# Order of the weight loads and rotation of a pipelined step in an attention and LoRA kernel

## The diff under test

The loads of the weights, their rounding and their splits are taken out of the front of step 0 and put between the items of steps 0 to 4, in the order in which TensorE uses them. The step lists of GpSimd, ScalarE, VectorE and TensorE start at another item of the cycle (items that stood at the end of step T stand at the start of step T+1, with their tile number changed to match), and some items change places. The copies of the transposed probabilities of groups 2 and 3 go from VectorE to ScalarE, the copy of the tails goes the other way. Some items get other PSUM banks, with the waits of `freed` to match. The loops of the DMA queue run 3 steps further, for the stores stand 12 steps behind in place of 9 and the shifted values 7 in place of 5. The amount of arithmetic and of bytes is the same.

```diff
--- before.py
+++ after.py
@@ -134,11 +134,11 @@
         ob = sb("ob", [P, 2, DIM])
 
         ps = ctx.enter_context(nc.psum_tensor("ps", [P, BANKS, BANK], F32))
-        B_XT, B_KV, B_KT, B_TL = 0, 2, 6, 1
-        B_Q, B_QT = (5, 7), (7, 4)
-        B_S = ((5, 7), (1, 6), (3, 2), (0, 4))
-        B_PT = (7, 5, 3, 1)
-        B_O, B_HT, B_FFN, B_TGT = 4, 5, 6, 7
+        B_XT, B_KV, B_KT, B_TL = 3, 2, 6, 1
+        B_Q, B_QT = (5, 7), (0, 4)
+        B_S = ((5, 7), (1, 6), (0, 2), (3, 4))
+        B_PT = (0, 5, 5, 1)
+        B_O, B_HT, B_FFN, B_TGT = 4, 7, 6, 3
 
 
         B_Y = 0
@@ -225,20 +225,23 @@
                             sp.dma_start(v_skew[0:P - own, (T + 1) % DEEP, m], v_own[own:P, T % DEEP]).then_inc(s_vs[(T + 1) % DEEP], 16)
 
             def step(T):
+                skew_values(T - 7)
+                store(T - 12)
                 if T == 0:
+                    load_weight(0)
+                    load_norm_weights()
+                    load_weight(1)
+                    load_weight(6)
+                if T == 1:
+                    load_weight(3)
                     load_weight(2)
-                    load_norm_weights()
+                if T == 2:
                     load_weight(5)
-                    load_weight(0)
+                if T == 4:
                     load_weight(4)
-                    load_weight(6)
-                    load_weight(3)
-                    load_weight(1)
-                store(T - 9)
-                skew_values(T - 5)
                 load_x(T)
 
-            for T in range(0, TILES + 9):
+            for T in range(0, TILES + 12):
                 step(T)
 
             for n in range(2):
@@ -315,21 +318,21 @@
             zero_probs()
 
             def step(T):
+                norm_tails(T - 3, 2)
+                q_power(T - 1, 0)
+                norm_q(T - 1, 0)
+                norm_probs(T - 2, 1)
+                k_power(T - 1)
+                q_power(T - 1, 1)
+                norm_q(T - 1, 1)
                 norm_probs(T - 2, 2)
                 norm_probs(T - 2, 3)
+                norm_tails(T - 2, 3)
+                norm_tails(T - 2, 0)
                 norm_tails(T - 2, 1)
+                norm_probs(T - 2, 0)
                 x_rstd_power(T)
                 h_rstd_power(T - 5)
-                norm_probs(T - 2, 0)
-                norm_tails(T - 2, 2)
-                q_power(T, 0)
-                norm_tails(T - 2, 3)
-                norm_tails(T - 2, 0)
-                norm_q(T, 0)
-                norm_probs(T - 1, 1)
-                k_power(T)
-                q_power(T, 1)
-                norm_q(T, 1)
 
             for T in range(0, TILES + 5):
                 step(T)
@@ -459,36 +462,40 @@
                     nc.scalar.activation(tgT_h[:, T % 2], ps[:, B_TGT, 0:P], ACT.Copy).then_inc(s_tth, 1)
 
             def step(T):
-                if T == 0:
-                    high_weights(6)
+                if T == 2:
                     high_weights(4)
-                    high_weights(1)
-                    high_weights(0)
-                    high_weights(2)
-                    high_weights(5)
-                    high_weights(3)
-                high_y(T - 4, 0)
-                copy_q(T - 1, 0)
-                store_kT(T - 2)
+                copy_q(T - 1, 1)
+                store_qT(T - 2, 1)
                 square_q(T - 1, 1)
-                store_qT(T - 2, 1)
-                copy_q(T - 1, 1)
                 store_probs(T - 3, 1)
                 exps(T - 2, 1)
                 exps(T - 2, 2)
                 gate_exp(T - 6)
+                store_probs(T - 3, 3)
                 square_k(T - 1)
+                store_probs(T - 3, 0)
+                if T == 0:
+                    high_weights(1)
+                    high_weights(0)
+                    high_weights(6)
+                    high_weights(3)
                 high_x(T)
-                store_probs(T - 3, 0)
-                store_tails(T - 3)
+                store_probs(T - 3, 2)
+                high_h(T - 5)
                 store_v(T - 1)
                 high_tg(T - 6)
-                high_h(T - 5)
+                if T == 1:
+                    high_weights(5)
+                store_qT(T - 1, 0)
                 exps(T - 2, 3)
-                store_qT(T - 1, 0)
                 exps(T - 2, 0)
+                if T == 0:
+                    high_weights(2)
                 square_q(T, 0)
                 high_y(T - 3, 1)
+                high_y(T - 3, 0)
+                copy_q(T, 0)
+                store_kT(T - 1)
 
             for T in range(0, TILES + 6):
                 step(T)
@@ -706,52 +713,57 @@
                 nc.vector.tensor_scalar(qk_w[:], nw[:, 0:1], nw[:, 1:2], -float(HD) ** -0.5, ALU.mult, ALU.mult).then_inc(s_nw, 1)
 
             def step(T):
+                gate_share(T - 7)
+                h_var_eps(T - 6)
+                low_x(T - 1)
+                gate_t(T - 7)
+                store_tails(T - 4)
+                low_tg(T - 7)
+                low_h(T - 6)
+                inverse(T - 3, 2)
+                if T == 1:
+                    low_lora_weights()
+                eps_squares(T - 1)
+                norm_k(T - 2)
+                if T == 1:
+                    low_weights(3)
+                x_var_eps(T - 1)
+                add_x1(T - 7)
+                add_x(T - 5)
+                if T == 3:
+                    low_o_weights(0)
+                inverse(T - 3, 3)
+                h_statistics(T - 5)
+                inverse(T - 3, 0)
+                if T == 1:
+                    low_weights(2)
+                if T == 2:
+                    low_o_weights(1)
+                sum_q(T - 1, 0)
+                low_y(T - 4, 1)
+                low_y(T - 4, 0)
                 if T == 0:
-                    low_o_weights(0)
-                    low_weights(3)
+                    low_weights(1)
                     low_weights(0)
-                    low_lora_weights()
-                    low_weights(4)
-                    low_weights(1)
-                    low_weights(2)
-                    low_o_weights(1)
                     set_masks()
                     norm_weights_product()
-                mask_and_max(T - 3, 2)
-                mask_and_max(T - 3, 3)
-                mask_and_max(T - 3, 0)
-                gate_max(T - 7)
-                gate_max_normed(T - 7)
-                store_probs(T - 4, 3)
-                inverse(T - 3, 1)
-                centre_h(T - 6)
-                gate_inverse(T - 7)
-                sum_q(T - 2, 1)
-                sum_k(T - 2)
-                gate_share(T - 7)
-                x_var_eps(T - 1)
-                low_x(T - 1)
-                gate_t(T - 7)
+                if T == 3:
+                    low_weights(4)
                 x_statistics(T)
-                store_probs(T - 4, 2)
-                inverse(T - 3, 2)
-                low_tg(T - 7)
-                low_h(T - 6)
-                norm_k(T - 2)
-                add_x1(T - 7)
-                add_x(T - 5)
-                h_statistics(T - 5)
+                mask_and_max(T - 2, 1)
+                mask_and_max(T - 2, 2)
                 x_mean_and_var(T)
-                inverse(T - 3, 3)
                 h_mean_and_var(T - 5)
-                inverse(T - 3, 0)
-                low_y(T - 4, 1)
-                low_y(T - 4, 0)
-                h_var_eps(T - 5)
-                eps_squares(T - 1)
-                sum_q(T - 1, 0)
                 centre_x(T)
-                mask_and_max(T - 2, 1)
+                mask_and_max(T - 2, 3)
+                gate_max(T - 6)
+                gate_max_normed(T - 6)
+                mask_and_max(T - 2, 0)
+                centre_h(T - 5)
+                inverse(T - 2, 1)
+                sum_q(T - 1, 1)
+                sum_k(T - 1)
+                gate_inverse(T - 6)
 
             for T in range(0, TILES + 7):
                 step(T)
...
@@ TensorE: step(T), the order of the items alone (the waits of freed follow the banks) @@
+                    transpose_probs(T - 3, 1)
+                    scores(T - 2, 1)
                     scores(T - 2, 2)
                     scores(T - 2, 3)
                     scores(T - 2, 0)
                     project_ffn(T - 6)
                     transpose_probs(T - 3, 3)
+                    transpose_probs(T - 3, 0)
                     project_kv(T - 1)
                     project_out(T - 4, 0)
                     transpose_x(T)
-                    transpose_probs(T - 3, 0)
+                    transpose_h(T - 5)
+                    transpose_probs(T - 3, 2)
                     transpose_tails(T - 3)
-                    transpose_probs(T - 3, 2)
-                    transpose_h(T - 5)
+                    transpose_q(T - 1, 0)
                     transpose_tg(T - 6)
                     project_out(T - 4, 1)
                     add_lora(T - 6)
-                    transpose_q(T - 1, 0)
```

(58 more changed lines are left out.)

## The program it belongs to

```python
# x: (32, 512, 256); H=16 heads, KV=4, HD=64, window 128; E=8 experts of rank 16; all float32
x = x + attn(layernorm(x))
x = x + ffn(layernorm(x))

def attn(x):
    q, k, v = x @ wq.T, x @ wk.T, x @ wv.T            # split into heads of 64
    q, k = rmsnorm(q, q_norm_w), rmsnorm(k, k_norm_w) # per head
    scores = q k^T / 8, masked to (i >= j) & (i - j < 128)
    return (softmax(scores) @ v) @ wo.T               # 4 q heads share one kv head

def ffn(x):
    gate = softmax(x @ gate_w.T)
    t = einsum("nh,erh->ner", x, lora_U)
    return x @ weight.T + einsum("ne,eor,ner->no", gate, lora_V, t) / 16
```

## The kernel as it stood

| what | before |
|---|---|
| time, median of 3 runs | 339.1 us (338.41 to 339.25) |
| the profiled execution's own time | 339.4 us |
| its span in the profile | 337.5 us (cores 334.7 to 337.5) |
| TensorE (PE) busy | 290.0 us, 86% |
| ScalarE (ACT) busy | 236.0 us, 70% |
| VectorE (DVE) busy | 215.2 us, 64% |
| GpSimd (POOL) busy | 210.7 us, 62% |
| granted TensorE clock, core means | 0.985 to 0.988 |
| HBM read, written | 5.25 MB, 2.10 MB |

### Profiler output for the unedited kernel

One profiled execution on the slowest core, in us unless ns is written; L12 is line 12 of the kernel. 1 busy time (PEld: TensorE's weight loads), 2 busy tenths in 40 slices (PEclk: granted clock), 3 DMA queues, 4 the chain that ended last, 5 costly groups with the idle time before them and its releaser, 6 DMA issues.

```text
span 337.5 us, 9128 instructions; the slowest of 8 cores (334.7 to 337.5 us)
## 1 busy us (share of the span) xinstructions
PE 290.0 (86%) x2848; PEld 254.1 (75%) x2848; DVE 215.2 (64%) x1026; ACT 236.0 (70%) x824; POOL 210.7 (62%) x253
## 2 busy tenths in 40 slices
PE   0001989999999999999999999999999999898863
PEld 0001767778889889898989898989898989798742
DVE  0047366594848586877767695959584948585552
ACT  1150489987887787887878787878877787885210
POOL 4000479979596849596867676767686777825000
PEclk9999999999999999999999999999999999999995
DMA  7800011101000101011010102020101010101000
GB/s 191 247 13 0 1 49 48 49 2 34 2 2 1 48 19 45 20 34 34 20 30 20 47 2 64 2 63 3 34 2 47 3 51 0 50 2 34 16 17 32
DMA packets 11568, 11.62 MB, mean 34 GB/s; under 512 B 1664, under 2 KB 10752, under 8 KB 11520
## 3 DMA queue, kind: packets, MB, share of 16 engines
q1 hardware_dynamic: 11520, 11.03, 11.4%
HBM read 5.25 MB, written 2.10 MB: 22 GB/s over the span
## 4 chain that ended last, share of the span: by engine, by line
PE 77%; DVE 7%; issue 5%; ACT 3%; DMA 3%; POOL 2%; SPq 2%; DVEq 0%; ACTq 0%; POOLq 0%
PE ps L763 14%; PE ps L765 12%; PE ps L764 12%; PE ps L808 9%; PE ps L841 9%; PE ps L817 8%; PE ps L769 7%; DMA w_plain<-w_qkv 3%; PE ps L849 3%; PE ps L826 2%; SPq L209 2%; DVE soft L590 1%; DVE yT_l L621 1%; DVE wqkv_l L501 1%; POOL q_r L264 1%
## 5 line engine op out<-in xcount | busy, mean ns | idle before, releaser
L413 ACT ACTIVATE soft<-soft,neg_max 128x160 f32<-128x160 f32 (+4 forms) x256 | 102.0, 408 | 12.4 <-DVE neg_max L590 12.4
L295 POOL TENSOR_TENSOR soft<-soft,rden 128x512 f32<-128x512 f32 x64 | 66.7, 1045 | 30.6 <-DVE rden L597 30.1
L264 POOL TENSOR_TENSOR q_r<-q_ms,minus_half 128x8 f32<-128x8 f32 x32 | 53.0, 1656 | 35.8 <-DVE q_ms L573 35.8
L590 DVE CUSTOM_DVE_ANT_0 soft<-ps,mask_band 128x160 f32<-128x160 f32 (+4 forms) x256 | 58.5, 299 | 3.0 <-PE ps L808 3.0
L413 ACT ACTIVATION_READ_ACCUMULATOR soft<-soft,neg_max 128x1 f32 x256 | 50.2, 196 | 0.0
L621 DVE TENSOR_TENSOR yT_l<-ps,yT_h 128x512 fp32r<-128x512 f32 x32 | 20.6, 685 | 39.0 <-ACT yT_h L440 39.0
L763 PE MATMUL ps<-wqkv_h,xT_h 128*128 128x512 f32 x96 | 42.9, 447 | 2.9 <-DVE xT_l L541 2.5
L817 PE MATMUL ps<-ident,soft 128*128 128x128 f32 x256 | 38.7, 274 | 1.4 <-DVE yT_l L621 0.9
L808 PE MATMUL ps<-kT,qT 64*128 64x160 f32 (+4 forms) x512 | 38.6, 298 | 1.5 <-DVE yT_l L621 1.3
L765 PE MATMUL ps<-wqkv_l,xT_h 128*128 128x512 f32 x96 | 39.0, 406 | 0.0
L763 PE MATMUL ps<-wo_h,yT_h 128*128 128x256 f32 x128 | 37.7, 295 | 1.4 <-DVE yT_l L621 1.4
(11 more groups left out here) (98 smaller groups left out, 693.0 us busy)
## 6 DMA issues: line engine op xcount, KB each, us to landing
v_skew<-v_own SPq DMA_DIRECT2D x28, 96.0 KB, 2.2
xs<-x SPq DMA_DIRECT2D x16, 128.0 KB, 2.7
out<-ob SPq DMA_DIRECT2D x16, 128.0 KB, 1.7
w_plain<-w_qkv SPq DMA_DIRECT2D x2, 512.0 KB, 8.0
w_plain<-w_o SPq DMA_DIRECT2D x1, 1024.0 KB, 11.5
v_skew<-v_own SPq DMA_DIRECT2D x28, 32.0 KB, 1.9
w_plain<-w_qkv SPq DMA_DIRECT2D x2, 256.0 KB, 11.6
w_plain<-w_ffn SPq DMA_DIRECT2D x1, 392.0 KB, 12.7
```

What stands on the lines that cost most here:

```text
L264: pool.tensor_tensor(q_r[:, T % DEEP, c], q_ms[:, T % DEEP, c], minus_half[:, 0:8], ALU.pow).then_inc(s_qr[n], 1)
L295: pool.tensor_tensor(chunk, chunk, rden[:, T % DEEP, g].unsqueeze(3).to_broadcast([P, 2, 2, P]), ALU.mult).then_inc(s_pn[g], 1)
L413: last = nc.scalar.activation(probs, probs, ACT.Exp, bias=neg_max[:, T % DEEP, g, half, i:i + 1], scale=-1.0, accum_out=den[:, T % DEEP, g ...
L590: last = nc.vector.tensor_tensor_reduce(soft_of(T, g, half)[:, SPAN * i + begin:SPAN * (i + 1)], ps[:, B_S[g][half], 2 * P * i + begin:2 * ...
```

## Forecast, written ahead of the run

The prediction took TensorE to bound the kernel once begun, after 31.25 us of doing nothing. It summed 339.1 - 20.8 (earlier start) + 2.5 (charges of 2 and 0.5) = 320.8 us, and predicted 320.5 us, range 316 to 326.

## Timing with the edit

Run time went down by 6.0%.

The changed kernel takes 318.82 us against 339.0 us, a ratio of 0.9399 (95% interval 0.9375 to 0.9424): 20.2 us less. One execution of the changed kernel took 347.37 us, with the granted clock of one die's cores at 0.854 to 0.935; the medians here run over all executions, and the ratios leave out such slow ones. The profiled execution took 319.08 us, with a span of 317.2 us (cores 315.5 to 317.2) and core means of the granted clock from 0.981 to 0.986. Busy times of the slowest core: TensorE 289.6 us (290.0 before), ScalarE 242.9 (236.0), VectorE 210.7 (215.2), GpSimd 212.1 (210.7). The bytes are the same. So the work stayed and idle time went.

The account below looks back on a forecast made before the run.

Parts of the forecast that it names:

- Step 1: Head of the kernel: awaited weights land at 8 to 10 us, first projection starts at about 12 us, not 32.84; 20.8 us less.
- Step 2: First four tiles: about 6 us of VectorE splitting and 4 us of ScalarE rounding mostly hide under TensorE; 2 us charged.
- Step 3: ScalarE over the run: exchanged copies add 0.6 us per tile but stay under TensorE; 0.5 us charged.
- The feared limit: All 16 tiles: fuller, reordered ScalarE queue limits, 1.4 us more each, 22 us in all, ending about 341; slower given 0.03.
- Step 4: Whole run and its end: TensorE's own work and the drain stay as they are; no time charged.

## Review

### Why the prediction of 320.5 us was right, and which of its terms were not

**The main cause: TensorE starts its first projection at 12.15 us instead of 32.84.** That is 20.7 us of a head in which it had nothing to do (19.7 us by the means of the eight cores, 31.96 to 12.28), and the time fell by 20.2 us (339.0 to 318.82 us). With the weights put back in front and everything else of the change kept, the kernel took 338.64 us: the rotated lists, the exchanged copies and the new banks by themselves give 0.8 us of the 20.2 by the medians (ratio to before 0.9976, 0.9958 to 0.9994). With only the weights spread, in the old lists, it took 321.56 us, and 319.98 us once the late splits stood behind the normalisation of k. So the earlier start is shown to be the cause of nearly all of the gain. From that last kernel to the changed one 1.6 us remain (319.98 to 318.39 us on one chip); some 1.0 us of them lie in the drain, behind the last projection of q, k and v, where TensorE idles as long in both and its clock fell earlier in the kernel with the old lists, and whether the lists, the copies or the banks do it stays open.

**Order of the loads and place of the splits need each other.** With the old load order alone brought back the kernel took 330.54 us, because the part wanted first landed last (18.17 us). With the rounding and splits alone brought back to the front it took 332.26 us, because everything waited for the 1 MB of output weights. Either half undone gives back 11 to 13 us.

**Step 1, the start of the first projection.** The prediction had it wait for the weights of the second q columns (q1), landing at 8 to 10 us, and put the first projection at about 12 us. It started at 12.15 us, but by another path. The q1 part landed at 8.76 us, as estimated, and was rounded by 9.8 us; ScalarE was then idle for 1.44 us before x came. The chain ran through the two halves of the weights of the first q columns (landed at 6.17 us), their rounding and split, 1.3 us of masks, and the statistics and centring of x until 10.42 us. The prediction left this VectorE path out. By its own path the start would have come at 10.7 us (12.15 less the 1.44 us of idling); it also counted the transpose of x behind the rounding, though the transpose did not wait for it. That the number fits to 0.2 us is in part luck. The path matters to whoever goes on from here: the q1 part had 1.44 us to spare.

**Step 2, 2 us for the moved splits and roundings.** Mis-sized. TensorE's idle time in the 45 us behind the first projection rose from 3.23 to 4.06 us, 0.8 us net. With the splits in front and the rotated lists it was 2.5 us, so the splits cost about 1.5 us of stalls and the rotation gave back 0.8, a gain that the prediction did not have. "Most hides under TensorE's work" held, but it hangs on the place: in the old lists the late splits ahead of the normalisation of k, and not behind it, held TensorE for 1.79 and 1.11 us and made the kernel 1.0 to 1.6 us slower (by the gain over the kernel before on the same chip, and by the bare medians).

**Step 3, 0.5 us for the fuller ScalarE.** Nothing of it was seen. ScalarE's busy time rose from 236.0 to 242.9 us, and in the middle of the run TensorE's idle time went from 1.41 us to 1.33 us in 222 us. The feared limit, 1.4 us more per tile, did not come.

**Step 4, TensorE's work and the drain stay.** Held: 289.6 us busy against 290.0, and 10.67 us idle in the last 38 us against 10.65, with a granted clock of 0.84 there against 0.88 on these two cores.

The sum 339.1 - 20.8 + 2.5 = 320.8 us was 2.0 us above the measured 318.82, since the two charges of 2.5 us together were in truth a net 0.8 us of idle time. The remaining 0.3 us is less than the spread of the runs (318.02 to 319.08 us).

### What to carry to other kernels

Where the main engine is dense from its first real instruction on, as here, look at its start first: write down, for the first instruction, the chain of load, preparation and input, and move everything else out of it on every engine of that chain and on the DMA queue. Undoing either the order of the loads or the place of the splits gave back more than half here. Then place each moved item behind the one that the main engine needs next: splits of 0.9 to 1.2 us, one of them waiting for a late producer, cost 1.0 to 1.6 us of time by standing a few places too early in an in-order list.

### What the runs showed of the hardware that was not expected

**The first matmuls run at half rate, although the clock row reads full.** In the changed kernel TensorE was idle for 10.56 us and had the granted clock at 1.00 in every stretch up to the drain; its first projection matmuls of 512 columns still start 0.43 us apart, which is the 1.2 GHz level, and from 18.55 us on they start 0.23 us apart, near the 2.4 GHz level:

```profile
17.44 0.63 PE L775 MATMUL ps<-wqkv_h,xT_h 128*128 128x512 f32 x1
17.86 0.62 PE L776 MATMUL ps<-wqkv_h,xT_l 128*128 128x512 f32 x1
18.29 0.43 PE L777 MATMUL ps<-wqkv_l,xT_h 128*128 128x512 f32 x1
18.55 0.39 PE L775 MATMUL ps<-wqkv_h,xT_h 128*128 128x512 f32 x1
18.79 0.39 PE L776 MATMUL ps<-wqkv_h,xT_l 128*128 128x512 f32 x1
```

In the drain, where the row reads 0.50, matmuls of 392 columns start 0.33 us apart, which is the same 1.2 columns per ns as 512 in 0.43 us:

```profile
309.05 0.53 PE L777 MATMUL ps<-wffn_l,hT_h 128*128 128x392 f32 x1
309.38 0.53 PE L775 MATMUL ps<-wffn_h,hT_h 128*128 128x392 f32 x1
```

The kernel before has the same after 31 us of idling, with 12 matmuls at the slow spacing where the changed one has 14: two times 0.2 us more. Over the eight cores of the same two executions the count runs from 9 to 14 before and from 6 to 14 in the changed kernel. The Trainium skill, "TensorE: Matmul & The Clock Gate", section "Part 1: The HAM clock gate", says that the throttled clock is the default state and that activity releases it, which agrees with these spacings; it also says that the same kernel can show 6, 11 or 14 slow matmuls in different runs, which agrees with these counts, so the two are no cost that I put down to the change.

**A small load waits for what stands before it on its queue.** The 128 KB of lora V weights were the fifth of the old weight loads, took 12.0 us from issue to landing and could only be rounded at 15.90 us. Third in the new order, they took 4.6 us, and the q0 halves 3.6. The first line is from the kernel before, the others from the changed one:

```profile
w_plain<-w_v SPq DMA_DIRECT2D x1, 128.0 KB, 12.0
...
w_plain<-w_qkv SPq DMA_DIRECT2D x2, 256.0 KB, 3.6
w_plain<-w_ffn SPq DMA_DIRECT2D x1, 392.0 KB, 10.1
w_plain<-w_v SPq DMA_DIRECT2D x1, 128.0 KB, 4.6
```

The Trainium skill, "DMA: Bandwidth & Descriptors", section "Queues, rings and completion order", says that each DMA engine takes the descriptors of a ring in their order. The landing times here agree with it: a load lands about when the bytes ahead of it are through, whatever its own size.
